# Attention over 16 groups of rows: written out in place of a loop on the engines

**Profiler page.** The page is one execution under the profiler, slowest core; times in us unless marked ns, Lnnn a source line. Parts: engine busy times, 40 slices in busy tenths (PEclk is TensorE's granted clock), DMA queues, the critical chain, the costliest instruction groups (busy, mean ns, idle before and its releaser), DMA issues. The chain is left out here.

```text
span 3522.8 us, 53306 instructions
## 1 busy us (share of the span) xinstructions
PE 3391.7 (96%) x17568; PEld 2405.0 (68%) x17568; DVE 2721.2 (77%) x4770; ACT 1238.0 (35%) x3561; POOL 1556.6 (44%) x1306
## 2 busy tenths in 40 slices
PE   6999999999999999999999999999999999799999
PEld 4667777777777777777777777777777776343343
DVE  5677878787878787878787878787787877677775
ACT  2333333333333333333333333333333333333333
POOL 5544444444444444444444434444444443333343
PEclk9999999999999999999999999999999999899999
DMA  6445353535343534343444444443435344122111
GB/s 216 153 146 183 126 170 128 166 120 166 131 165 127 171 125 161 131 165 133 154 139 142 149 137 156 141 154 127 166 121 168 131 156 167 63 72 72 66 63 51
DMA packets 155406, 482.59 MB, mean 137 GB/s; under 512 B 14316, under 2 KB 27116, under 8 KB 137988
## 3 DMA queue, kind: packets, MB, share of 16 engines
q1 hardware_dynamic: 155140, 479.06, 40.5%
HBM read 422.38 MB, written 56.62 MB: 136 GB/s over the span
## 5 line engine op out<-in xcount | busy, mean ns | idle before, releaser
L403 POOL TENSOR_TENSOR rot<-rot,turned 128x512 f32<-128x512 f32 x768 | 979.8, 1291 | 1491.6 <-DVE turned L627 1137.9
L467 ACT ACTIVATE probs<-ps_s,neg_max 128x128 f32<-128x128 f32 x1024 | 360.9, 369 | 336.0 <-DVE neg_max L595 336.0
L591 DVE TENSOR_TENSOR acc<-ps_out,acc 128x512 f32<-128x512 f32 x512 | 354.0, 691 | 136.0 <-PE ps_out L708 132.1
L462 ACT ACTIVATE q_hi<-ps_q 128x512 fp32r<-128x512 f32 x256 | 153.3, 599 | 808.5 <-PE ps_q L708 808.4
L706 PE MATMUL ps_out<-v_ring,ctx_hi 128*128 128x512 f32 x1024 | 415.3, 406 | 17.6 <-issue 10.6
L570 DVE TENSOR_TENSOR q_lo<-ps_q,q_hi 128x512 fp32r<-128x512 f32 x256 | 177.1, 692 | 325.3 <-ACT q_hi L462 325.2
L706 PE MATMUL ps_q<-xt_hi,wq_ring 128*128 128x512 f32 x1024 | 400.7, 391 | 17.8 <-issue 12.8
L708 PE MATMUL ps_out<-v_ring,ctx_lo 128*128 128x512 f32 x1024 | 400.8, 391 | 0.0
L707 PE MATMUL ps_out<-v_ring,ctx_hi 128*128 128x512 f32 x1024 | 400.0, 391 | 0.0
L708 PE MATMUL ps_q<-xt_hi,wq_ring 128*128 128x512 f32 x1024 | 399.0, 390 | 0.0
L707 PE MATMUL ps_q<-xt_lo,wq_ring 128*128 128x512 f32 x1024 | 398.9, 390 | 0.0
(11 more groups left out here) (143 smaller groups left out, 6579.3 us busy)
## 6 DMA issues: line engine op xcount, KB each, us to landing
wq_ring<-wq_split SPq DMA_DIRECT2D x240, 512.0 KB, 3.2
v_ring<-v_split SPq DMA_DIRECT2D x120, 1024.0 KB, 4.8
kcq_ring<-kcq_split SPq DMA_DIRECT2D x240, 384.0 KB, 3.1
xn<-x_dram SPq DMA_DIRECT2D x16, 1024.0 KB, 7.5
acc<-x_dram SPq DMA_DIRECT2D x32, 512.0 KB, 3.7
attended<-acc SPq DMA_DIRECT2D x32, 512.0 KB, 5.0
out_dram<-result SPq DMA_DIRECT2D x64, 256.0 KB, 2.0
y_rest<-attended SPq DMA_DIRECT2D x12, 1024.0 KB, 5.7
```

What stands on the lines that cost most here:

```text
L403: nc.gpsimd.tensor_tensor(rot[:, at, j], rot[:, at, j], turned[:, j], ALU.add).then_inc(rot_sum, 1)
L467: last = nc.scalar.activation(probs[:, side, b], ps_s[side][:, b * P:(b + 1) * P], ACT.Exp, bias=neg_max[:, side, b:b + 1], accum_out=row_ ...
L591: nc.vector.tensor_tensor(acc[:, b], ps_out[:], acc[:, b], ALU.add).then_inc(acc_added, 1)
```

**Timings so far.**

| what | value |
|---|---|
| median of 3 runs | 3524.87 us (3520.61 to 3525.45) |
| profiled execution | 3524.62 us, span 3522.8 us |
| TensorE (PE) busy | 3391.7 us, 96% |
| VectorE (DVE) busy | 2721.2 us, 77% |
| GpSimd (POOL) busy | 1556.6 us, 44% |
| ScalarE (ACT) busy | 1238.0 us, 35% |
| instruction queues q8 and q14 | 2.70 MB in 165 packets, 0.83 MB in 101 packets |

**Computes.**

```python
B, S, D = 64, 128, 512; H, K, DC, DQ, R = 16, 128, 128, 384, 64
q_hk   = (layernorm(x) @ Wq.T).reshape(B, S, H, K)
q_big  = rope(einsum('bshk,hkq->bshq', q_hk, w_kc_q))
kv_r   = rope(ctx)
q_r    = einsum('bshq,hqr->bhsr', q_big, W_qr)
k_r    = einsum('bld,hdr->bhlr', kv_r, W_kr)
attn   = softmax(einsum('bhsr,bhlr->bhsl', q_r, k_r))
ctx_c  = einsum('bhsl,bld->bhsd', attn, kv_r)
x      = x + einsum('bhsd,hkd->bshk', ctx_c, w_kc_kv).reshape(B, S, H*K) @ Wo.T
x      = x + experts(layernorm(x))          # top 2 of 8 experts
```

**Modification.** The loop over groups 2 to 14 is replaced by the same slots laid out in the program with the group's number as a constant.

```diff
         def over_slots(eng, slot):
-            for g in range(2):
+            for g in range(GROUPS):
                 for p in range(PAIRS):
                     slot(Slot(g, p))
-            with eng.Fori(2, GROUPS - 1) as g:
-                for p in range(PAIRS):
-                    slot(Slot(g, p))
-            for p in range(PAIRS):
-                slot(Slot(GROUPS - 1, p))
             for p in range(3):
                 slot(Slot(GROUPS, p))
```

**Outcome.** The edit saved 0.93% of the run time.

The kernel with the attention written out takes 3489.93 us (median of 4 runs, 3487.84 to 3494.81) against 3523.64 us for the kernel before (3520.61 to 3525.45): a ratio of 0.9907, with a 95% interval from 0.989 to 0.9924. That is 33.7 us less. The forecast was 3501 us, with a range of 3494 to 3510: the sign was right, the size too small.

The account below looks back on a forecast made before the run. TensorE was taken to bound the attention before and after, so its idle time at the 12 jumps would be saved in full: 3524.9 - 23.4 = 3501.5 us, predicted as 3501 us with a range of 3494 to 3510.

Parts of the forecast that it names:

- TensorE is the limit in the attention: Attention, 260 to 440 us before the loop: TensorE busy all 180 us, VectorE 146, GpSimd 82; TensorE stops paid in full.
- 23.4 us for the jumps: Loop's 12 jumps back: TensorE idle 12.8 us before first query products plus 10.6 before output products, 1.95 us a jump.
- The busy times of the 180 us stretches: TensorE work in 180 us: 180 written out, 177.9 in the loop; about 2 us less, taken as agreeing with 1.95 a jump.
- All of it TensorE's, with slack elsewhere: Whole 23.4 us lies on TensorE's path; little expected beyond, VectorE only about 80% busy when TensorE runs through.
- Counts in registers cost little: Loop's wait counts worked out in registers: named among what the change removes, given no time of their own.
- The rival, that long straight code has to be waited for: Each of 13 newly written groups pays 5.8 us of issue waits instead of a jump: 3577 us; chance of slower 0.04.

**Why the prediction was right in sign and too small.**

**TensorE is the limit in the attention, so its stops are paid in full: right.** After the change it is busy for all 1980 us from 620 to 2600 us, at the full clock (granted 1.00); before it was busy for 1959.9 us of them.

**The main cause.** At each of the 12 jumps back of the loop TensorE stood still for code to be fetched, twice per jump, and written-out code has no such stops. With TensorE alone written out the kernel took 3496.0 us against 3523.3, which is 27.3 of the 33.7 us; with TensorE alone left looped it took 3524.8 us, no gain. With two groups in a pass, 5 jumps in place of 12, it took 3503.6 us. Each stop ends soon after a code packet of 16,384 B has landed (1.8 to 2.0 us at the first, 1.4 to 1.8 us at the second). The branch itself is recorded with 3.3 to 3.9 us where it jumps and with 0.08 us where it leaves the loop, and its end follows the first packet's by 1.3 to 1.5 us at all 12 jumps. That the first stop is a fetch is read from these times. That the second stop is the fetch of the following block was shown by moving TensorE's code by 56 instructions: the stop went from all passes, and 14.4 us with it. The Trainium skill, "Runtime: NRT & Kernel Launch", section "Instruction fetch mechanics", says that code streams in sequentially in blocks of 16 KiB and that a taken branch out of the blocks at hand forces a fetch before execution goes on; the packets of 16,384 B and the stops of this trace agree.

**The term that failed: 23.4 us for the jumps.** It was the sum of the idle times that the trace of before lists for TensorE at the tops (12.8 + 10.6 us). The two traces laid side by side show 30.4 us there, 2.5 us a jump: the list counts too little. Idle time runs from a product's recorded end, but that end is 0.16 us behind the moment at which the next product would have started in a full stream (0.39 us recorded, 0.23 us from start to start). The Trainium skill, "Perfetto Trace Analysis", section "Summary: the profiler window per engine type", calls the end that is reported for TensorE an estimated one, and the 0.16 us here agrees. The first product after a stop also takes 0.33 us to the next start, 0.10 us more than in the stream. That is 0.26 us for each of 24 stops, 6.2 us; the products right behind make up the other 0.8 us.

A further 1.8 us, for which the prediction's sum had no term, lie ahead of the transposes of the next group's rows, 0.15 us a group. They are not the jump's: the loop's last group, which no jump follows, loses 0.15 us there as well, and so does every looped group with two groups in a pass. So they go with the register instructions of a looped group. With 0.1 us elsewhere, 30.4 + 1.8 + 0.1 = 32.3 us is what the two traces give over the 12 passes that end in a jump.

The busy times of the 180 us stretches could not correct it: busy time is counted from the same recorded ends, so the 2.1 us that were missing in a loop stretch are too few by the same amount. What would have corrected it stood in the trace of before, as the time from one group to the next. The eviction of the rotated context, once a group, from 429.9 us on and in the last two groups:

```profile
L507 ACT ACTIVATE kvt_hi<-ps_rows x14: 597/597/599, 429.9 to 2803.4; 128x512 fp32r<-128x512 f32 x14
```

```profile
L507 ACT ACTIVATE kvt_hi<-ps_rows x2: 597/598/599, 2623.2 to 2803.4; 128x512 fp32r<-128x512 f32 x2
```

From 429.9 to 2623.2 us there are 12 jumps, one per group: 2193.3 / 12 = 182.8 us. The last group has none after it: 180.3 us by the unrounded starts. 12 x 2.5 = 30 us, and from the 3524.9 us that were known then this gives 3494.9 us, 5 us above the measured time where the forecast was 11 us above it.

**All of it TensorE's, with slack elsewhere: nearly.** With TensorE alone written out it lost 4.9 us to the other engines' loops, 3.8 us of them because VectorE then stood 2.4 us at each top and TensorE caught up with it at an output product. These idle times had been hidden behind TensorE's own stops. Writing out all engines removed this, too.

**Counts in registers cost little: as assumed.** With two groups in a pass, groups without a jump between them were 180.18 to 180.27 us apart, against 180.03 to 180.12 us with constants: 0.15 us a group, 2 us for all 13.

**The rival, that long straight code has to be waited for: wrong here.** The two longest issue waits of the start-up stayed about what they were (3.2 and 1.6 us, once each, against 3.1 and 1.9 us), none came in groups 2 to 14, and TensorE's code queue moved less in the longer program, 138 packets in place of 165. Looped code was fetched anew in every pass: between 620 and 2600 us a pass of the loop brought about 10 packets, a written-out group about 8.

**The range.** 3494 to 3510 us was set around a term taken as exact that was a lower bound, so its lower end lay too close. Of the 11 us by which the forecast missed, 7 us are this term and 2 us the register instructions. The other 2 us lie within the scatter: runs of one kernel spread over 7 to 11 us, and in the profiles group 1 begins anywhere from 240 to 246 us in kernels whose program up to there is the same.

**What to carry to other kernels.**

In this kernel a loop whose limiting engine was full paid 2.7 us a pass of 180 us, 2.5 us of it at the jump back. Writing it out, or putting more work in a pass, gave that back, and it had to be done on all engines for the last few us, since VectorE's idle time at its own jump showed once TensorE's was gone. To price such a gap, take the time from one pass to the next against a pass without the jump, rather than the idle time listed for TensorE.

**What was not expected of the hardware.**

A jump stopped TensorE twice here: 1.4 us at the target and 1.2 us 12 products later, by the two traces side by side. The second stop fits a target near the end of a 16,384 B block of code. Moving the target by 56 instructions, with nothing else changed in the loop, took the second stop away in all passes. That this loop's cost depended on where its first instruction lay was nowhere in the forecast.
